# Setup order and last feed-forward in halves of 256 tokens

**Profile.** How to read it: one execution, slowest core, us unless ns; L and a number is a source line. 1 busy time by engine, 2 the same in 40 slices (tenths; PEclk the granted TensorE clock), 3 DMA queues, 4 the chain that set the end, 5 groups by cost and what they waited for, 6 DMA issues and landing times.

```text
span 938.3 us, 10306 instructions
## 1 busy us (share of the span) xinstructions
PE 752.8 (80%) x3752; PEld 372.9 (40%) x3793; DVE 767.3 (82%) x1057; ACT 468.7 (50%) x694; POOL 73.5 (8%) x149
## 2 busy tenths in 40 slices
PE   2646617698879899897898998877989999995756
PEld 1212203245544344454443444544434446552322
DVE  2999998989997779889978798799877995525466
ACT  5755644448665262476653624766536234441330
POOL 1000000111100002111000021110000211100000
PEclk9777757999999999999999999999999999998778
DMA  8622210445400003654000036540000373300001
GB/s 316 250 67 95 101 56 12 101 102 159 100 12 23 1 12 90 191 146 113 12 23 1 12 89 191 147 113 12 23 1 12 80 190 90 90 1 0 1 0 45
DMA packets 30306, 72.25 MB, mean 77 GB/s; under 512 B 5808, under 2 KB 5808, under 8 KB 28464
## 3 DMA queue, kind: packets, MB, share of 16 engines
q1 hardware_dynamic: 19792, 46.94, 17.0%
q0 software_dynamic: 6144, 16.79, 7.6%
q10 hardware_dynamic: 4320, 7.87, 2.5%
HBM read 33.82 MB, written 4.19 MB: 41 GB/s over the span
## 4 chain that ended last, share of the span: by engine, by line
PE 42%; DVE 31%; issue 9%; ACT 7%; DMA 6%; SPq 4%; POOL 1%; DVEq 0%; ACTq 0%
PE bank L1308 12%; DMA stacks<-rows 5%; PE bank L1320 5%; PE bank L1247 4%; PE bank L1161 4%; PE bank L1236 4%; PE bank L1218 3%; SPq L300 3%; DVE negmax L963 3%; PE bank L1187 2%; ACT region L504 2%; PE bank L1220 2%; DVE fn L847 2%; PE bank L1153 1%; DVE num L861 1%
## 5 line engine op out<-in xcount | busy, mean ns | idle before, releaser
L963 DVE TENSOR_REDUCE negmax<-bank 128x4 f32<-128x512 f32 (+2 forms) x96 | 98.7, 1036 | 40.9 <-PE bank L1194 22.6
L504 ACT ACTIVATE region<-bank 128x384 f32<-128x384 f32 (+1 forms) x192 | 95.5, 523 | 66.1 <-PE bank L1221 63.5
L1218 PE MATMUL bank<-stacks 128*128 128x512 f32 (+3 forms) x256 | 104.8, 416 | 29.2 <-ACT region L504 22.1
L300 POOL DMA_DIRECT2D stacks<-rows x128 | 69.5, 551 | 735.3 <-DVE region L746 351.5
L1161 PE MATMUL bank<-h,wqkv 128*128 128x512 f32 x256 | 115.7, 603 | 7.6 <-DVE region L1114 4.2
L1187 PE MATMUL bank<-stacks 128*128 128x128 f32 (+3 forms) x256 | 81.0, 411 | 10.2 <-DMA stacks<-rows 5.8
L1308 PE MATMUL bank<-region,gate_q 128*128 128x512 bf16 x244 | 62.9, 397 | 23.4 <-DVE region L746 23.0
L1161 PEld LDWEIGHTS bank<-h,wqkv 128*128 128x128 f32 x256 | 48.7, 194 | 66.1 <-issue 55.7
L1218 PEld LDWEIGHTS bank<-stacks 128*128 128x128 f32 x256 | 51.0, 199 | 58.9 <-ACT region L504 39.2
L1114 DVE TENSOR_TENSOR region<-bank,region 128x1024 f32<-128x1024 f32 x32 | 39.1, 1222 | 42.9 <-PE bank L1308 42.9
L1220 PE MATMUL bank<-maxrow,pick 128*128 128x384 bf16 (+3 forms) x236 | 74.0, 314 | 0.0
(11 more groups left out here) (158 smaller groups left out, 1380.4 us busy)
## 6 DMA issues: line engine op xcount, KB each, us to landing
stacks<-rows SPq DMA_DIRECT2D x128, 128.0 KB, 4.0
stacks<-rows POOLq DMA_DIRECT2D x128, 128.0 KB, 4.6
kt<-in_fside ACTq DMA_DIRECT2D x30, 256.0 KB, 3.2
h<-in_x SPq DMA_DIRECT2D x4, 1024.0 KB, 5.7
region<-in_w_gate SPq DMA_DIRECT2D x4, 1024.0 KB, 11.7
xt<-in_x SPq DMA_DIRECT2D x4, 1024.0 KB, 7.5
region<-in_w_up SPq DMA_DIRECT2D x4, 1024.0 KB, 5.7
region<-in_w_down SPq DMA_DIRECT2D x4, 1024.0 KB, 4.7
```

Of the source, the lines that this page charges most:

```text
L300: eng.dma_start(stacks[HD * r:HD * r + HD, at:at + 2, i, :].bitcast(F32), rows[mine, q:k + 1:k - q, :]).then_inc(stacked[s][i], 16)
L504: nc.scalar.activation(probs[:, i, P_AT[tiles[0]]:P_AT[tiles[0]] + columns], bank[4 + n % 2][:, 0:columns], ACT.Exp, scale=SCALE).then_inc ...
L963: nc.vector.tensor_reduce(o, scored, AX_X, ALU.max, negate=True).then_inc(max_taken, 1)
L1218: nc.tensor.matmul(o, ks[s][:, i, P * t:P * t + P], qs[s][:, i, P * t:T], start=True, stop=False, skip_group_check=True)
```

**Starting point.**

| what | value |
|---|---|
| time, median of 3 runs | 939.11 us (938.11 to 940.47) |
| the profiled execution's own time | 939.99 us |
| span of its trace | 938.3 us |
| busy over the span: PE, DVE, ACT | 752.8, 767.3, 468.7 us |
| mean DMA rate from 0 to 17.5 us of the span | 275 GB/s |
| a 256 KB load (kt), issue to landing | 3.2 us |
| stage 873 to 906 us: PE busy, DVE busy | 29.80, 13.72 of 33 us |
| stage 906 to 938 us: PE busy, DVE busy | 16.41, 24.26 of 32 us |

**Computes.**

```python
# x (4,512,512) f32, fside (4,512,512), cond (4,128); per layer: w, u (512,)
x = x + attn(bi_wkv(x, fside, fside, w1, u1, cond), w_qkv, w_o)   # 16 heads, causal
x = x + ffn(bi_wkv(x, fside, fside, w2, u2, cond), w_gate, w_up, w_down)

def bi_wkv(r, k, v, w, u, t):           # forward and backward decaying sums over tokens
    base = sigmoid(r) * (num / maximum(den, 1e-8))
    return base * (0.8 + 0.2 * tf)

def ffn(x, w_gate, w_up, w_down):       # q_act: blocks of 32 to E2M3, q_w: blocks of 32 to E2M1
    gate, up = q_act(x) @ q_w(w_gate).T, q_act(x) @ q_w(w_up).T       # 512 -> 2048
    return q_act(silu(gate) * up) @ q_w(w_down).T                     # 2048 -> 512
```

**Change tried.** The DMA of the first weight chunk is now SyncE's first; the small inputs are issued by ScalarE, and the first `x` behind the third chunk. The magnitudes of chunk 0 come before part of the constants, its transposes after one matmul of the copy instead of four, and the first tanh goes into the loop over chunks. The scans move by half a unit between chunks, and the projections of values stand ahead of the down weights' transposes. In the last turn the joins come in another order, and scales, rounding, gate, up, second rounding, down and output run in two halves of 256 tokens, with the down product of half 0 among the gate and up products of half 1.

```diff
             s, at = g % 2, at_stack[g % 2]
+            if b == 0 and g == 1:
+                eng.wait_ge(quartered, 2 * WC + FC)
...
-            for t, d in ((condb, cond), (wu[:, 0, :], w1), (wu[:, 1, :], w2), (wu[:, 2, :], u1), (wu[:, 3, :], u2)):
-                sp.dma_start(t, d).then_inc(small_in, 16)
-            for j in range(2):
-                sp.dma_start(kt[:, j, :], fside[0, :, j, :]).then_inc(k_in[j], 16)
-            sp.dma_start(h[:, :, :], x[0]).then_inc(h_in, 16)
             sources = [(w, c) for w in (w_gate, w_up) for c in range(WC)]
             for n, (w, c) in enumerate(sources):
                 if n >= 4:
                     sp.wait_ge(quartered, n - 3)
                 sp.dma_start(landing(n), w[:, :, 512 * c:512 * c + 512]).then_inc(chunk_in[n % 4], 16)
+                if n == 0:
+                    for j in range(2):
+                        sp.dma_start(kt[:, j, :], fside[0, :, j, :]).then_inc(k_in[j], 16)
+                if n == 2:
+                    sp.dma_start(h[:, :, :], x[0]).then_inc(h_in, 16)
                 if n == 3:
                     sp.dma_start(wqkv[:, :, :], w_qkv).then_inc(weights_in, 16)
                     sp.dma_start(wo[:, :, :], w_o).then_inc(weights_in, 16)
...
+            for t, d in ((condb, cond), (wu[:, 0, :], w1), (wu[:, 1, :], w2), (wu[:, 2, :], u1), (wu[:, 3, :], u2)):
+                act.dma_start(t, d).then_inc(small_in, 16)
...
             nc.scalar.activation(tf[:, :], tf[:, :], ACT.Exp, scale=-1.0).then_inc(exp_w, 1)
-            act.wait_ge(setup, 4)
+            magnitudes(0)
+            act.wait_ge(setup, 5)
             nc.scalar.activation(half_ln_gain[:, :], gain_all[:, :], ACT.Ln).then_inc(exp_w, 1)
             act.wait_ge(exp_w, 4)
             nc.scalar.activation(two_root_gain[:, :], half_ln_gain[:, :], ACT.Exp, scale=0.5).then_inc(exp_w, 1)
-            act.wait_ge(setup, 5)
+            act.wait_ge(exp_w, 5)
             nc.scalar.activation(half_ln_gain[:, :], half_ln_gain[:, :], ACT.Copy, scale=0.5).then_inc(exp_w, 1)
-            table(0)
-            act.wait_ge(h_in, 16)
-            nc.scalar.activation(h[:, :, :], h[:, :, :], ACT.Tanh, scale=0.5).then_inc(tanh_ready, 1)
-            table(6)
...
             cap_exp(-1, CJ)
             own_exp(-1, CJ)
-            magnitudes(0)
             magnitudes(1)
             block_copy(0)
...
+                if n == 0:
+                    weigh(-1, CJ, 1)
+                    cap_exp(-1, CJ + 1)
+                elif n % 2:
+                    weigh(-1, u + 1, 0)
                 if n + 1 < 2 * WC:
                     block_scales(n + 1)
-                if n % 2 == 0:
-                    weigh(-1, u, 1)
-                    cap_exp(-1, u + 1)
+                if n % 2:
+                    weigh(-1, u + 1, 1)
...
+                if n == 0:
+                    table(0)
+                    act.wait_ge(h_in, 16)
+                    nc.scalar.activation(h[:, :, :], h[:, :, :], ACT.Tanh, scale=0.5).then_inc(tanh_ready, 1)
+                    table(6)
...
-            weigh(-1, 8, 0)
-            weigh(-1, 8, 1)
-            cap_exp(-1, 9)
+            load_k(-1, 8)
+            reciprocals(-1, 8)
+            own_exp(-1, 9)
+            copy_values(0, (2, 3))
...
-                    reciprocals(-1, n // 2 + 4)
-                    own_exp(-1, n // 2 + 5)
-                else:
-                    weigh(-1, n // 2 + 5, 0)
-                    weigh(-1, n // 2 + 5, 1)
-                    cap_exp(-1, n // 2 + 6)
                 if n == 2 * WC:
-                    copy_values(0, (2, 3))
+                    high_parts(0, 0)
+                    low_parts(0, 0)
                 elif n == 2 * WC + 1:
-                    high_parts(0, 0)
+                    load_k(-1, 9)
+                    reciprocals(-1, 9)
+                    own_exp(-1, 10)
                 elif n == 2 * WC + 2:
-                    low_parts(0, 0)
+                    weigh(-1, 10, 0)
+                    weigh(-1, 10, 1)
+                    cap_exp(-1, 11)
...
             ch = Chain(dve, wq_steps, 0, 0)
             cap(-1, CJ)
             top_magnitude(ch, 0, True)
+            decays()
             block_maxima(ch, 0)
+            forward(-1, CJ, 0)
             for n in range(2 * WC):
                 u = CJ + n // 2
                 if n + 1 < 2 * WC:
                     top_magnitude(ch, n + 1, True)
                 sum_weights(ch, n, n, landing(n), rounded(n))
+                if n == 0:
+                    forward(-1, CJ, 1)
+                    cap(-1, CJ + 1)
                 if n + 1 < 2 * WC:
                     block_maxima(ch, n + 1)
                 if n % 2 == 0:
-                    forward(-1, u, 0)
-                    forward(-1, u, 1)
-                    if u > CJ:
-                        finish(-1, u - 1)
-                    cap(-1, u + 1)
-                else:
                     backward(-1, u, 0)
                     backward(-1, u, 1)
                     add_own(-1, u)
+                else:
+                    forward(-1, u + 1, 0)
+                    forward(-1, u + 1, 1)
+                    finish(-1, u)
+                    cap(-1, u + 2)
                 round_weights(ch, n, n, rounded(n))
-            finish(-1, 2 * CJ - 1)
             first = 2 * WC
             for c in range(FC):
                 top_magnitude(ch, first + c, c == 0)
                 if c < 2:
-                    forward(-1, 8, c)
+                    backward(-1, 8, c)
                 elif c == 2:
-                    cap(-1, 9)
-            backward(-1, 8, 0)
+                    add_own(-1, 8)
+            forward(-1, 9, 0)
             block_maxima(ch, first)
...
+            def part_product(b, n):
+                part, f = n // (FJ // 2), n % (FJ // 2)
+                at = b * (FJ // 2) + n
+                dve.wait_ge(silu_ready, at + 1)
+                dve.wait_ge(up_ready, at + 1)
+                nc.vector.tensor_tensor(inter[:, 2 * f:2 * f + 2, columns_of(part)], up_bank(n), silu[:, n % 2, :, 0:HALF],
+                                        ALU.mult).then_inc(inter_ready, 1)
...
+            def part_scales(qc, b, part):
+                mine = columns_of(part)
+                dve.wait_ge(tops, b * (FJ // 2) + (part + 1) * (FJ // 2))
+                qc.link(nc.vector.tensor_tensor(top_e[:, mine], top2[:, 0, mine], top2[:, 1, mine], ALU.max))
+                qc.link(nc.vector.tensor_scalar(top_e[:, mine].bitcast(U16), top_e[:, mine].bitcast(U16), 0x7F80, None, ALU.bitwise_and))
+                act_scales(qc, BLOCK // FJ, mine)
+            def part_round(qc, part, c):
+                mine = columns_of(part)
+                round_acts(qc, inter[:, 4 * c:4 * c + 4, mine], last_q[c][:, :, mine], last_q16, mine).then_inc(iq_ready, 1)
+            def part_out(b, part):
+                for k in range(2):
+                    pair = xt[:, 2 * k:2 * k + 2, columns_of(part)]
+                    dve.wait_ge(down_ready, b + 2 + part)
+                    nc.vector.tensor_tensor(pair, bank[2 * part + k][:, :].rearrange("p (j t) -> p j t", j=2), pair,
+                                            ALU.add).then_inc(out_ready, 1)
+            def last_ffn(qc, b):
+                steps = FJ // 2
+                for part in range(2):
+                    mine = columns_of(part)
+                    act_scales(qc, BLOCK // CJ, mine)
+                    round_acts(qc, ratio2[:, :, mine], xq[:, :, mine], last_q16, mine).then_inc(xq_ready, 1)
+                for n in range(steps):
+                    part_product(b, n)
+                    if n:
+                        part_top(b, n - 1)
+                part_top(b, steps - 1)
+                part_scales(qc, b, 0)
+                for n in range(FC):
+                    for f in (2 * n, 2 * n + 1):
+                        part_product(b, steps + f)
+                        if f:
+                            part_top(b, steps + f - 1)
+                    part_round(qc, 0, n)
+                part_top(b, 2 * steps - 1)
+                part_scales(qc, b, 1)
+                part_round(qc, 1, 0)
+                part_out(b, 0)
+                for n in range(1, FC):
+                    part_round(qc, 1, n)
+                part_out(b, 1)
             def turn(b, more):
...
@@ -1092,7 +1228,12 @@
                 for j in range(CJ):
                     dve.wait_ge(proj_ready, b * CJ + j + 1)
                     nc.vector.tensor_tensor(xt[:, j, :], bank[j][:, :], xt[:, j, :], ALU.add).then_inc(x2_ready, 1)
-                    if j == 0:
+                    if not more:
+                        if j % 2:
+                            join(j - 1)
+                        if j == 1:
+                            join(1)
+                    elif j == 0:
                         add_own(b, 8)
                     elif j == 1:
                         forward(b, 9, 0)
@@ -1100,8 +1241,12 @@
                         cap(b, 10)
```

(126 more changed lines are left out.)

92 lines of the change are left out of this document (60 added, 32 removed).

**After the run.** Run time went down by 2.5%.

The kernel with the change takes 916.19 us (median of 4 runs, 914.99 to 917.65); the kernel before takes 939.79 us beside it (938.11 to 940.82). The ratio is 0.9751, with a 95% interval of 0.9730 to 0.9773: 23.6 us less. The profiled execution took 914.99 us, with a span of 913.2 us in its trace. Busy over the span are PE 759.0, DVE 772.7 and ACT 471.0 us. DVE has 5.4 us more work than before and ends 25 us earlier, so what went away is waiting.

The account below looks back on a forecast made before the run. VectorE was taken to pace the setup (busy 88.46 of 96.50 us) and to round alone near the end of the last turn. From 939.1 us, 10 us off the setup and 12 us off the last turn gave 917 us, range 907 to 926.

Parts of the forecast that it names:

- 10 us in the setup: Setup: net saving forecast from the earlier start, shorter chain and scan order, less about 2 us given back.
- 12 us in the last turn: Last turn: about 6 us from earlier gate and up, 9.5 us of hidden rounding, about 4 us lost again.
- VectorE paces the setup, so an earlier start is kept: Setup, 17.5 to 114 us: VectorE busy 88.46 of 96.50 us, able to start only after chunk 0's magnitudes.
- The magnitudes can begin at about 7 us, 8 us earlier: Setup start: chunk 0, issued first at about 1 us, lets ScalarE's magnitudes begin at about 7 instead of 15.48 us.
- The chain on chunk 0 gets 2 to 3 us shorter: Setup: with one copy ahead of chunk 0's transposes, the chain to its first step shrinks 2 to 3 us.
- The tanh in the loop and the late chunks give 2 us back: Setup: tanh with table loads inside the loop, and later chunks sharing the DMA, cost about 2 us.
- The order of scans is worth 1 or 2 us: Setup: no VectorE work is removed, so the later order of scans saves only 1 or 2 us.
- Gate and up come 6 us forward in the last turn: Last turn: joins in the new order and a half-size first rounding start gate and up about 6 us earlier.
- Half of the second rounding, 9.5 us, hides, and 4 us are lost again: Last turn: 9.5 us of rounding runs under half 1's products; TensorE hold-ups and smaller instructions cost about 4 us.
- No weight load shows at 256 columns: Last turn: matmuls double at half the columns, with no visible weight-load cost, judged from four transposes taking 0.39 us.
- a kernel made slower by its weight loads, at about 955 us: Last turn, rival: 384 pairs 0.1 us dearer each add 38 us against 22 saved; slower by over 0.3%: 0.03.

**Why the prediction was right, and which of its steps were not.**

The kernel fell by 23.6 us to 916.19 us, where 917 us were forecast from 10 us in the setup and 12 us in the last turn. The main cause is VectorE's waiting at the two ends of the kernel, taken away in two separate places of nearly the same size: ahead of its first maxima over the attention scores it fell from 27.1 to 17.7 us, and in the last turn from 33.8 to 16.5 us, against 5.8 us more work there. With the setup's part alone the kernel took 928.76 us (11.0 us off), and with the last turn's part alone 929.05 us (10.7 us off). The two add up to 21.7 us, within the intervals of some 3 us of the 23.6. That the total came within 1 us of the forecast is partly luck, since two of the setup's terms missed in opposite ways.

- *VectorE paces the setup, so an earlier start is kept.* Right. VectorE has 164.6 us of work ahead of its first maxima before and 164.5 us after; its idle time there fell from 27.1 to 17.7 us. With only the front of the setup changed (chunk 0 first in the queue, its magnitudes early, its transposes after one copy, the tanh in the loop), VectorE's first rounding step on chunk 0 came 5.7 us earlier and the first maxima 4.8 us earlier; that kernel took 932.84 us, 6.9 us off.
- *The magnitudes can begin at about 7 us, 8 us earlier.* Wrong: they began at 11.47 us, 4.0 us earlier. The chunk's own transfer was nearly right: 6.8 us from issue to landing against 6.1 us in the forecast, so it was there at 7.7 us. The step that failed is the wait: the forecast let ScalarE wait for the chunk alone. But ScalarE stands behind the small inputs, and these, 2 KB each, took 7.2 us beside SyncE's chunks and loads where they took 1.7 us ahead of them; ScalarE could go on at 10.63 us. The Trainium skill says in "DMA: Bandwidth & Descriptors", section "Queues, rings and completion order", that each DMA engine goes round the queues that have work and changes only after a whole packet. The trace's 7.2 us are in line with small loads that share engines with large ones; the small inputs changed their queue and their place at once, and no run parts the two. With the old order of transfers and everything else of the new setup, the small inputs were there at 4.71 us, the magnitudes began at 13.84 us and the kernel took 931.02 us. So leading with the chunk is worth 1.4 to 2.1 us at the first maxima in the traces and 2.7 us in the ratios, and the intervals leave the size loose.
- *The chain on chunk 0 gets 2 to 3 us shorter.* A little too much: from the start of the magnitudes to the first step it went from 11.2 to 9.4 us, 1.7 us.
- *The tanh in the loop and the late chunks give 2 us back.* Too much, if anything: where only the front is new, 0.9 us are lost between the first step and the first maxima. Nearly all of it stands at the maxima themselves, where VectorE waits 2.88 us for TensorE instead of 2.02. With the setup of before that wait was 1.87 to 2.93 us in four traces, so the tanh and the chunks are not shown to cost anything.
- *The order of scans is worth 1 or 2 us.* Too small: with its order of scans, values and transposes the whole setup brought the first maxima 4.0 us further forward than its front alone, and the medians differ by 4.1 us. The forecast asked only whether work was removed. It overlooked waits that work can fill. Ahead of the first step VectorE has 1.7 us more of its work done and idles 1.5 us less. Behind it VectorE's wait of 1.98 us for the whole steps of the first down chunk is gone, and that for TensorE at the first maxima went from 2.88 to 1.56 us, against a new wait of 1.05 us for ScalarE at a scan. So the setup's 10 us came out right by luck: 4 us too many at the start met 2 to 3 us too few here, and 1 us of loss too many in the step before.
- *Gate and up come 6 us forward in the last turn.* Right, 6.1 us. The joins in their new order fill VectorE's wait for the projections; alone they took the kernel to 935.61 us, 4.1 us off (3.4 us in the trace, 3.0 of them ahead of gate and up). The other 3.1 us are the first rounding at half size, by the traces alone: with joins and halves but without the interleaving the kernel took 934.00 us, and its ratio of 0.9954 is that of the joins alone.
- *Half of the second rounding, 9.5 us, hides, and 4 us are lost again.* Right as a net, 5.4 us; the two terms were not measured apart. With the halves but without the interleaving (half 0 rounded only behind all gate and up products) the stretch behind the start of gate and up took 65.0 us, as before, and with it 59.7 us. The loss is partly VectorE's own: 60.2 us of work in the last turn instead of 54.4 us, since an operation of half the size takes more than half the time (1.22 us against 2.29, 0.69 against 1.23). The Trainium skill gives in "VectorE: DVE Perf Modes", section "The TRN2 errata", (N + 151) / 0.96 ns for an fp32 add of N elements a partition, an estimate of 1.22 us for 1024. The trace agrees with it for a product of fp32 into fp8, 1.22 us.
- *No weight load shows at 256 columns.* Right: eight pairs of load and matmul follow each other in 0.87 us, 0.109 us each, and eight of 512 columns in 1.73 us. The forecast had read this off transposes of 128 columns. So a kernel made slower by its weight loads, at about 955 us, did not come. The Trainium skill says in "TensorE: Matmul & The Clock Gate", section "Part 2: What happens when you issue a matmul", that weights of the next tile load while this tile's matmul runs. The trace agrees: in 4.00 us of such matmuls TensorE is busy for all 4.00 us and its weight load for 3.60 us.

What stays open: the stretch between the first maxima and the last turn took 654.3 us in the trace of the changed kernel, 658.5 us before and 655.8 to 660.0 us in six other kernels in which its instructions were the same. In one feed-forward of it TensorE's granted clock was 0.98 and the time 84.2 us, in another 1.00 and 82.5 us. Whether the change makes the higher clock likelier was not tried.

**What to carry to other kernels.**

Before a stage is reordered, add up the pacing engine's busy time to a fixed milestone and compare it with the time at which the milestone comes: the difference is all that an order can win, even where no work goes away. At the end of a kernel, where nothing of a next turn is left to fill with, look at what a cut into halves is interleaved with: here the stretch from gate and up to the end took 65.0 us in halves without interleaving, as uncut, and 59.7 us with it. Count the fixed time of the doubled instructions against it. And when a large transfer is moved to the front, look at what its consumer waits for besides it: here the chunk was there at 7.7 us and the small inputs at 10.6 us.

**What the runs showed of the hardware that was not expected.**

Two loads of 2 KB landed 7.2 us (median) after their issue beside a load of 1 MB and those that follow it, and 1.7 us ahead of them. And TensorE's granted clock falls twice in the last turn. By stage in the kernel after (columns as above):

```profile
853.50:856.50 3.00, 3.00 (x15) 2.13 (x16) 2.69 (x15) 0.60 (x1) 0.00 (x0) 0.50 0.02 5
861.00:865.00 4.00, 4.00 (x39) 3.60 (x37) 2.19 (x5) 2.74 (x6) 0.00 (x0) 1.00 0.00 0
898.20:901.80 3.60, 3.50 (x16) 2.24 (x16) 3.52 (x7) 0.00 (x0) 0.00 (x0) 0.54 0.41 146
902.00:908.00 6.00, 4.63 (x40) 3.68 (x41) 4.98 (x9) 0.00 (x0) 0.00 (x0) 1.00 0.00 0
```

Behind a wait of 9.34 us gate and up begin at a granted clock of 0.50, the lower of the two levels, 1.2 GHz, and run at 1.00, 2.4 GHz, from about 857 us on. The clock falls once more at the first rounding of half 1 that stands alone: behind a wait of 3.06 us for VectorE the 16 matmuls from 898.20 us run at 0.54, and those from 902 us at 1.00:

```profile
898.19 3.51 PE L1420 MATMUL bank<-h,down_q 128*128 128x256 bf16 x16 [3.06 <-DVE h L806]
...
901.99 1.92 PE L1420 MATMUL bank<-h,down_q 128*128 128x256 bf16 x16 [0.29 <-DVE h L806]
```

The second fall costs nothing here: the slow matmuls end at 901.70 us, and the next wait 0.29 us more for VectorE's rounding.
